# Scan stage of a two-layer decoder on eight cores: one tile for near and far pairs, order of ScalarE's work, and gated loads

## The chip, the cores and the metric

The kernel runs on all 8 cores of one Trainium2 chip. Each pair of cores shares one batch item of four; both cores of a pair compute the first layer for all 512 tokens of the item, and each takes half of the tokens in the second layer. No data passes between the cores. The metric is device time in microseconds (us) of the slowest core.

## The reference, cut to what matters

The change lies in the first block, a selective scan, and in the loads ahead of it. Of the six blocks the rest is named only.

```python
def scan_block(x, W_in, conv_w, conv_b, W_x, A_log, D, W_out):
    xz = einsum('bld,ed->ble', x, W_in)
    x_in, z = split(xz, 2, axis=-1)                 # 256 channels each
    xc = silu(causal_conv4(x_in, conv_w) + conv_b)  # depthwise, 4 taps
    ssm = einsum('bld,ed->ble', xc, W_x)
    Bm, Cm, dt = ssm[..., :64], ssm[..., 64:128], softplus(ssm[..., -1])
    A = -exp(A_log)
    def step(h, inp):                               # over the 512 tokens
        x_t, B_t, C_t, dt_t = inp
        h = exp(A * dt_t) * h + x_t[:, :, None] * (B_t[:, None, :] * dt_t)
        return h, einsum('bds,bs->bd', h, C_t)
    y = scan(step, 0, (xc, Bm, Cm, dt)) + xc * D
    return (y * silu(z)) @ W_out.T

x = layernorm(x + scan_block(x, ...))
x = layernorm(x + memory_block(ctx, x, ...))        # strided convolution, shifts
x = layernorm(x + quantised_ffn(x, ...))            # weights rounded to -1, 0, 1
x = layernorm(x + causal_attention(x, ...))         # 16 heads of 8
x = layernorm(x + cross_attention(x, ctx, mask, ...))
x = layernorm(x + mixture_of_experts(x, ...))       # 8 experts and a shared one
```

## The kernel before

Every engine has a program of its own, written out in order; semaphores join them. Nothing is scheduled by a planner, so each engine's queue is exactly the order of the code.

**Loads.** SP issues the load of `xT` (256 KB), and right behind it eight packs of constants: `pack_conv` (135.5 KB), `pack_bc` (320 KB), `pack_lev` (576 KB), `pack_lmask` (112 KB), `pack_ffn` (768 KB), `pack_out` (384 KB), `pack_cross` (748 KB), `pack_mem` (576 KB), and three small ones. ScalarE issues the load of `w_in` (256 KB) on its own queue.

**Input and convolution.** TensorE multiplies `w_in` with `xT` in four products of 128x512 (L970; c = 0, 1 give x_in, c = 2, 3 give z). ScalarE copies x_in with the last tap (`conv_first`), VectorE adds the other three taps for each of the two channel halves (L677, `conv_done`). ScalarE then applies Silu to both halves of z (`zs`), and only behind them to both halves of the convolution (`xc`). TensorE's products for B, C and dt (L974, L985, L990) and its turns (L978) start at `xc[:, 0]`.

**The scan, as matrix products over four tiles of 128 tokens.** `decays(t)` (L995, L996) and an Exp on ScalarE give the decay factors `dec`; GpSimd multiplies them with B (`bt`, L392), VectorE with C (`decayed(t)`, L703 and L705). `levels(t)` (L1008 to L1016) are small products that give the weights of pairs of tokens: far pairs (64 and 32 apart) into bank 6, near pairs (inside blocks of 32) into banks 0 and 1, several levels side by side. The rest of a tile goes in five steps:

- `far_blocks(t)`, ScalarE: three copies of far blocks into `far`.
- `mixing(t)`, VectorE: masks the near levels (L723, two operations), adds them to `near` (128x32, L727), and spreads `near` into the block diagonal of `mix` with the mask `own_block` (L728).
- `carry(t)`, TensorE: two matmuls on constant data (`keep_warm`, L965), then the state of the tile (L1026); `state(t)`, VectorE, adds it to the one before (L711, L714).
- `outputs(t)`, TensorE, for each channel half: `xdt` with `mix` (L1037), with `far` (L1038), and from the second tile on the carried state (L1040). `skip(t)` on VectorE (L735) and the gate by z on GpSimd (L399) follow.
- `project(t)`, TensorE: the identity times `xtok` (the residual, L1046), then W_out (L1049), added up in banks 7 and 4.

TensorE's order is levels(0), carry(0), a small sum for the weights' scale (L1069), levels(1), outputs(0), levels(2), carry(1), outputs(1), levels(3), project(0), carry(2), outputs(2), project(1), outputs(3), project(2), two products for cross attention (L1088, L1089), project(3). `levels(t)` from the second on waits for VectorE's mask and ScalarE's far copies of the tile before.

**Weights of the FFN.** ScalarE sums the absolute values of three weight matrices (`sizes`), TensorE and VectorE turn the sums into scales (`winv`, L749 and L750), and ScalarE rounds the three in two operations each. These lie between the far copies on ScalarE:

```python
act.wait_ge(winv_ready, 1)
act.wait_ge(pool_set, 4)
for i, (w, q) in enumerate(...):
    far_blocks(i)
    do(wtmp[:], w, ACT.Identity, scale=winv[:, i:i + 1], bias=magic[:, 0:1]).then_inc(w_rounded, 1)
    act.wait_ge(w_rounded, i + 1)
    do(q, wtmp[:], ACT.Sign, bias=magic[:, 1:2]).then_inc(w_quant, 1)
```

VectorE's order in this stage is decayed(0), decayed(1), `bsuf` (L744), mixing(0), decayed(2), state(0), the scales, mixing(1), decayed(3), mixing(2), skip(0), state(1), mixing(3), skip(1), state(2), skip(2), statistics of the first two tiles, skip(3).

Of the kernel before, what the change touches and what calls it, by code (L numbers as in the profile page):

```python
# [16 lines left out]
P = 128  # L17
# [51 lines left out]
    "pack_lmask": ("lmask", "own_block", "identb"),  # L69
# [4 lines left out]
def decoder(nc, a, shapes, out):  # L74
    with ExitStack() as ctx:
# [51 lines left out]
        lmask, own_block, identb = (views[n] for n in PACKS["pack_lmask"])  # L127
# [32 lines left out]
        near = level_mem(NEAR * SMALL, [SMALL])  # L160
        far = level_mem(2 * P, [NT, P])
        mix = mix_mem(NT * P, [NT, P])
# [68 lines left out]
        loaded = {n: sem("ld_" + n) for n in [*PACKS, "x", "w_in", "small"]}  # L231
# [30 lines left out]
        mix_ready = sem("mix_ready")  # L262
        hp_ready = sem("hp_ready")
# [62 lines left out]
        def arrived(engine, *which):  # L326
            for n in which:
                engine.wait_ge(loaded[n], 16)
# [13 lines left out]
        @block.sync  # L342
        def _(sp):
            sp.dma_start(xT[:], a["xT"]).then_inc(loaded["x"], 16)
            for n in ("pack_conv", "pack_bc", "pack_lev", "pack_lmask", "pack_ffn", "pack_out", "pack_cross", "pack_mem"):
                sp.dma_start(packs[n][:], a[n]).then_inc(loaded[n], 16)
            sp.dma_start(mask[:], a["mask"]).then_inc(loaded["small"], 16)
            sp.dma_start(ctx_tok[:], a["ctx_tok"]).then_inc(loaded["small"], 16)
            sp.dma_start(line[:], a["line"]).then_inc(loaded["small"], 16)
            sp.wait_ge(ya_ready, 1)  # L350
            for n in ("pack_att", "pack_sel"):
                sp.dma_start(packs[n][:], a[n]).then_inc(loaded[n], 16)
            for e in range(0, SLICES, 3):
# [12 lines left out]

        @block.gpsimd
        def _(pool):
# [12 lines left out]
            pool.memset(far[:], 0.0).then_inc(pool_set, 1)  # L381
# [58 lines left out]
        def _(act):  # L440
# [3 lines left out]
            act.dma_start(w_in[:], a["w_in"]).then_inc(loaded["w_in"], 16)  # L444
# [3 lines left out]
            for c in range(NC):  # L448
                act.wait_ge(xz_ready, c + 1)
                do(cacc[:, c], bank[c][:], ACT.Identity, scale=conv_w[:, c, TAPS - 1:TAPS],  # L450
                   bias=chan[:, c, 0:1]).then_inc(conv_first, 1)
            for c in range(NC):
                act.wait_ge(xz_ready, NC + c + 1)
                do(zs[:, c], bank[NC + c][:], ACT.Silu).then_inc(z_act, 1)
            for c in range(NC):
                act.wait_ge(conv_done, c + 1)
                do(xc[:, c], cacc[:, c], ACT.Silu).then_inc(xc_ready, 1)
# [37 lines left out]
            def far_blocks(t):  # L495
                act.wait_ge(lev_ready, t + 1)
                for lo, half in ((0, 64), (0, 32), (64, 32)):
                    last = do(far[lo:lo + half, t, lo + half:lo + 2 * half],
                              bank[6][lo:lo + half, lo + half:lo + 2 * half], ACT.Copy)
# [3 lines left out]

            act.wait_ge(winv_ready, 1)
            act.wait_ge(pool_set, 4)
            for i, (w, q) in enumerate(((wg[:], wgq[:]), (wu[:], wuq[:]),
                                        (wd[:].rearrange("p c n -> p (c n)"), wdq[:].rearrange("p c n -> p (c n)")))):
                far_blocks(i)
# [4 lines left out]
            far_blocks(NT - 1)  # L513
# [124 lines left out]
        def _(dve):  # L638
# [79 lines left out]
            def mixing(t):  # L718
                dve.wait_ge(lev_ready, t + 1)
                if t > 0:  # L720
                    dve.wait_ge(mix_ready, t)
                for b, first, end in ((0, 0, NEAR_A), (1, NEAR_A, NEAR)):
# [4 lines left out]
                chain(V.tensor_reduce(near[:], mm[:].rearrange("p l n -> p n l"), AX.X, ALU.add))  # L727
                V.tensor_tensor(tiles(mix[:, t], SMALL), near[:, None].broadcast_to([P, P // SMALL, SMALL]),  # L728
                                own_block[:], ALU.mult).then_inc(mix_ready, 1)
# [228 lines left out]
        def _(pe):  # L958
# [10 lines left out]
            for c in range(2 * NC):  # L969
                mmul(bank[c][:], w_in[:, c * P:(c + 1) * P], xT[:], start=True, stop=True).then_inc(xz_ready, 1)  # L970
# [49 lines left out]
            def carry(t):  # L1020
# [4 lines left out]
                keep_warm(2, 2)  # L1025
                mmul(bank[2][0:DS, 0:DI], bsuf[:, t], xdt[:, t], start=True, stop=True).then_inc(hp_ready, 1)  # L1026

            def outputs(t):
# [15 lines left out]
            def project(t):  # L1044
                dst = bank[(7, 4)[t // 2]][:, t % 2 * P:(t % 2 + 1) * P]
                mmul(dst, ident[:], xtok[:, t], start=True, stop=False)  # L1046
                pe.wait_ge(yg_ready, t + 1)
                for c in range(NC):
                    last = mmul(dst, ya[:, c, t * P:(t + 1) * P], w_out[:, c], start=False, stop=c == NC - 1)  # L1049
# [27 lines left out]
            pe.wait_ge(dec_ready, NT)  # L1077
            arrived(pe, "pack_out")
# [456 lines left out]
```

## Time and profile before

| | us |
|---|---|
| median of 3 runs | 180.76 (178.94 to 181.9) |
| profiled execution, its own time | 179.56 |
| its span, slowest core (core 3) | 177.8 |
| spans of the 8 cores | 174.7 to 177.8 |
| TensorE busy in the span | 150.0 (84%) |
| VectorE, ScalarE, GpSimd busy | 90.3, 72.9, 37.7 |

The profiled execution is one of the kernel's runs, looked at by the hardware profiler. Its span goes from the first to the last instruction of the slowest core; its own time is 1.76 us longer. Start times below count from the start of the span. "PEclk" is the share of TensorE's full clock that was granted. PE is TensorE, PEld its weight loads, DVE is VectorE, ACT ScalarE, POOL GpSimd, SP SyncE. Line numbers are those of the kernel before; ScalarE's operations all carry L442, that of a helper.

### The profile page before, as it was taken

To read this page: it belongs to the slowest core of one execution; us is meant where nothing else is said; L and a number is where in the kernel's file an instruction comes from. 1 tells how busy PE (TensorE), PEld (TensorE's weight loads), DVE (VectorE), ACT (ScalarE), POOL (GpSimd) and SP (SyncE) were. 2 spreads that over 40 slices of the span, in tenths; PEclk is the share of its full clock that TensorE was granted. 3 is DMA by queue.
4 is the path that set the end of the run, shared out by engine and by line. 5 is a ranking of instruction groups with operands and counts; after the bars stand their busy time and mean duration, and the time that the engine had idled before them with its cause. 6 is when DMAs were issued, how large, how long until landed. Compare 5 with 4: busy or idle time off the path is not lost.

```text
span 177.8 us, 2954 instructions; the slowest of 8 cores (174.7 to 177.8 us)
## 1 busy us (share of the span) xinstructions
PE 150.0 (84%) x1112; PEld 95.7 (54%) x1112; DVE 90.3 (51%) x296; ACT 72.9 (41%) x136; POOL 37.7 (21%) x57
## 2 busy tenths in 40 slices
PE   0597983999999799779997797999887899999990
PEld 0235441867864355444243254355455589999980
DVE  0081458445558997665878934033695344121124
ACT  2049591743000455235557525451136148323320
POOL 8000074011463000349103606300200200000002
PEclk9999998599999999999999555599999999999998
DMA  5998000009999400000000000000000000000001
GB/s 117 242 311 291 3 0 4 0 11 322 303 321 390 180 0 4 0 0 0 2 1 7 0 1 4 1 0 4 0 0 0 0 0 6 0 0 0 4 0 30
DMA packets 2728, 11.36 MB, mean 64 GB/s; under 512 B 457, under 2 KB 1049, under 8 KB 2202
## 3 DMA queue, kind: packets, MB, share of 16 engines
q1 hardware_dynamic: 2570, 10.91, 18.7%
q10 hardware_dynamic: 144, 0.26, 0.8%
q8 instruction: 9, 0.15, 0.3%
q14 instruction: 5, 0.04, 0.1%
HBM read 11.02 MB, written 0.13 MB: 63 GB/s over the span
## 4 chain that ended last, share of the span: by engine, by line
PE 61%; DVE 20%; issue 5%; ACT 5%; POOL 4%; DMA 3%; POOLq 0%; DVEq 0%; ACTq 0%
PE bank L1399 9%; PE bank L1381 9%; PE bank L1264 4%; PE bank L970 4%; PE bank L965 3%; DMA w_in<-in_w_in 3%; DVE level_mem L848 3%; PE bank L1217 2%; POOL rstd L385 2%; PE bank L1037 2%; DVE x L660 2%; PE bank L1244 2%; POOL decay_mem L392 2%; DVE stats L649 2%; PE bank L1199 2%
## 5 line engine op out<-in xcount | busy, mean ns | idle before, releaser
L965 PE MATMUL bank<-warm 128*128 128x512 bf16 x91 | 24.0, 400 | 1.2 <-DVE bsuf L744 1.2
L385 POOL TENSOR_TENSOR rstd<-var,minus_half 128x2 f32<-128x2 f32 (+1 forms) x12 | 7.5, 624 | 77.4 <-DVE var L654 77.2
L442 ACT ACTIVATE level_mem<-bank 128x512 f32<-128x512 f32 (+2 forms) x30 | 12.6, 436 | 24.6 <-PE bank L1381 16.9
L848 DVE CUSTOM_DVE_ANT_0 level_mem<-bank,s_pack_sel 128x512 bf16<-128x512 f32 (+1 forms) x32 | 16.9, 554 | 7.7 <-PE bank L1217 7.7
L1399 PEld LDWEIGHTS bank<-experts,level_mem 128*128 128x128 f32 x144 | 18.6, 191 | 1.1 <-ACT level_mem L442 0.2
L1399 PE MATMUL bank<-experts,level_mem 128*128 128x128 f32 x144 | 18.9, 276 | 0.0
L1381 PE MATMUL bank<-x5T,experts 128*128 128x256 f32 x72 | 18.5, 382 | 0.0
L948 DVE SCALAR_TENSOR_TENSOR hq_mem<-bank,gates,hq_mem 128x128 f32<-128x128 f32 x16 | 5.6, 350 | 18.7 <-PE bank L1399 18.7
L442 ACT ACTIVATE decay_mem<-bank 128x896 f32<-128x896 f32 (+1 forms) x12 | 9.7, 821 | 10.6 <-PE bank L1244 9.7
L965 PEld LDWEIGHTS bank<-warm 128*128 128x128 bf16 x91 | 8.7, 102 | 9.9 <-DVE bsuf L744 1.3
L1381 PEld LDWEIGHTS bank<-x5T,experts 128*128 128x128 f32 x72 | 12.4, 191 | 1.5 <-ACT x5T L442 0.5
L970 PE MATMUL bank<-xT,w_in 128*128 128x512 f32 x8 | 6.5, 988 | 6.6 <-DMA w_in<-in_w_in 6.6
L1217 PE MATMUL bank<-chan_mem,conv_mem 48*128 48x512 bf16 (+1 forms) x32 | 9.7, 371 | 1.5 <-DVE smax L848 1.3
L434 POOL TENSOR_TENSOR decay_mem<-decay_mem,s_pack_sel 128x384 int32<-128x384 int32 x6 | 6.0, 997 | 20.8 <-ACT decay_mem L442 20.8
L392 POOL TENSOR_TENSOR decay_mem<-decay_mem,token_mem 128x512 f32<-128x512 f32 x4 | 5.6, 1415 | 18.8 <-ACT decay_mem L442 18.8
L677 DVE SCALAR_TENSOR_TENSOR conv_mem<-bank,s_pack_conv,conv_mem 128x511 f32<-128x511 f32 (+2 forms) x6 | 4.4, 748 | 9.8 <-ACT conv_mem L442 9.6
L1244 PE MATMUL bank<-conv_mem,chan_mem 51*128 51x64 bf16 (+3 forms) x64 | 8.0, 280 | 0.4 <-ACT decay_mem L442 0.4
L442 ACT ACTIVATE chan_mem<-bank,s_pack_att 128x512 bf16<-128x512 f32 x8 | 5.5, 687 | 5.7 <-PE bank L1188 5.6
L970 PEld LDWEIGHTS bank<-xT,w_in 128*128 128x128 f32 x8 | 2.5, 330 | 9.6 <-issue 9.6
L1188 PE MATMUL bank<-token_mem,s_pack_sel 128*128 128x512 bf16 x24 | 6.5, 381 | 1.0 <-DVE token_mem L826 1.0
L1217 PEld LDWEIGHTS bank<-chan_mem,conv_mem 48*128 48x128 bf16 x32 | 2.5, 97 | 7.6 <-issue 5.1
L1244 PEld LDWEIGHTS bank<-conv_mem,chan_mem 51*128 51x128 bf16 x64 | 4.4, 107 | 3.7 <-issue 1.8
(254 smaller groups left out, 280.1 us busy)
## 6 DMA issues: line engine op xcount, KB each, us to landing
experts<-in_w SPq DMA_DIRECT2D x3, 1536.0 KB, 18.7
s_pack_sel<-in_pack_sel SPq DMA_DIRECT2D x1, 1712.0 KB, 10.1
s_pack_ffn<-in_pack_ffn SPq DMA_DIRECT2D x1, 768.0 KB, 10.9
s_pack_cross<-in_pack_cross SPq DMA_DIRECT2D x1, 748.0 KB, 12.8
s_pack_lev<-in_pack_lev SPq DMA_DIRECT2D x1, 576.0 KB, 8.6
s_pack_mem<-in_pack_mem SPq DMA_DIRECT2D x1, 576.0 KB, 13.4
s_pack_out<-in_pack_out SPq DMA_DIRECT2D x1, 384.0 KB, 11.5
s_pack_bc<-in_pack_bc SPq DMA_DIRECT2D x1, 320.0 KB, 7.2
```

Of the source, the lines that this page charges most:

```text
L385: pool.tensor_tensor(rstd[:, k - 1, tt], var[:, k - 1, tt], minus_half[:, tt], ALU.pow).then_inc(rstd_ready[k - 1], 1)
L392: pool.tensor_tensor(bt[:, t], dec[:, t], bs[:, None, t * P:(t + 1) * P].broadcast_to([P, 4, P]), ALU.mult).then_inc(bt_ready, 1)
L442: return nc.scalar.activation(out_, in_, func, **kw)
L848: last = V.tensor_tensor_reduce(out=masked_scores[:, n % 4, lo:lo + keys], in0=dst[:, lo:lo + keys], in1=tri_q[:, T - keys:], scale=1.0, s ...
L965: mmul(bank[free][:], warm[:, 0:P], warm[:], start=True, stop=True)
L970: mmul(bank[c][:], w_in[:, c * P:(c + 1) * P], xT[:], start=True, stop=True).then_inc(xz_ready, 1)
L1188: last = mmul(bank[(0, 7)[p % 2]][:], sel_k[:, p, i], part[0][i][:], start=i == 0, stop=i == 2)
L1217: last = mmul(dst[:, lo:lo + keys], stack_q[at(par), p, u * P:(u + 1) * P], stack_k[at(par), p, 0:keys], start=True, stop=True)
L1244: last = mmul(dst, stack_k[at(par, 3), n, t * P:(t + 1) * P], stack_q[at(par, 3), n, t * OWN:Q], start=True, stop=True)
L1264: last = mmul(bank[(7, 0)[hg]][32 * j:32 * j + 32, t * OWN:Q], vpad[:, t, 4 * g + j], rhs, start=s == 0 and t == 0, stop=s == 1 and t == N ...
L1381: last = mmul(dst[:, c * Q:(c + 1) * Q], experts[:, e, lo:lo + P], x5T[:], start=True, stop=True)
L1399: last = mmul(bank[2 + 2 * (e % 2) + u][:, 0:P], act_h[:, e % 2, c, u * P:(u + 1) * P], experts[:, e, FF + c * P:FF + (c + 1) * P], start= ...
```

## The change

Six edits:

1. SP waits for `xT` to have landed before it issues `pack_bc` and all that stands behind it. `w_in` is loaded in two halves with a semaphore each; the products of z wait for the second.
2. ScalarE applies Silu to `xc[:, 0]` ahead of z, and to `xc[:, 1]` behind z.
3. `mix` and `far` become one tile `mix`, cleared once by GpSimd. The far copies go into it as before. VectorE stops at `near`, now with two buffers; ScalarE copies its four blocks of 32x32 onto the diagonal (`near_blocks`). `outputs(t)` has one product for both; the spreading operation and the constant `own_block` go.
4. The rounding of the FFN's weights, and with it the wait for `winv`, moves behind the far and near copies of all four tiles.
5. The residual's four identity products become two of 256 columns, placed between levels(0) and carry(0).
6. `keep_warm`: three matmuls more ahead of levels(0), one instead of two in each of the three `carry(t)`.

`pack_lmask` shares a semaphore with `pack_lev`, and a wait for either waits for both.

```diff
         def _(sp):
             sp.dma_start(xT[:], a["xT"]).then_inc(loaded["x"], 16)
             for n in ("pack_conv", "pack_bc", "pack_lev", "pack_lmask", "pack_ffn", "pack_out", "pack_cross", "pack_mem"):
+                if n == "pack_bc":
+                    arrived(sp, "x")
                 sp.dma_start(packs[n][:], a[n]).then_inc(loaded[n], 16)
...
-            act.dma_start(w_in[:], a["w_in"]).then_inc(loaded["w_in"], 16)
+            for n, cols_ in (("w_in", slice(0, NC * P)), ("w_z", slice(NC * P, 2 * NC * P))):
+                act.dma_start(w_in[:, cols_], a["w_in"][:, cols_]).then_inc(loaded[n], 16)
...
+            act.wait_ge(conv_done, 1)
+            do(xc[:, 0], cacc[:, 0], ACT.Silu).then_inc(xc_ready, 1)
             for c in range(NC):
                 act.wait_ge(xz_ready, NC + c + 1)
                 do(zs[:, c], bank[NC + c][:], ACT.Silu).then_inc(z_act, 1)
-            for c in range(NC):
-                act.wait_ge(conv_done, c + 1)
-                do(xc[:, c], cacc[:, c], ACT.Silu).then_inc(xc_ready, 1)
+            act.wait_ge(conv_done, NC)
+            do(xc[:, 1], cacc[:, 1], ACT.Silu).then_inc(xc_ready, 1)
...
+            def near_blocks(t):
+                act.wait_ge(near_ready, t + 1)
+                for lo in range(0, P, SMALL):
+                    last = do(mix[lo:lo + SMALL, t, lo:lo + SMALL], near[lo:lo + SMALL, t % 2], ACT.Copy)
+                last.then_inc(mix_ready, 1)
+
+            for t in range(NT):
+                far_blocks(t)
+                near_blocks(t)
             act.wait_ge(winv_ready, 1)
-            act.wait_ge(pool_set, 4)
             for i, (w, q) in enumerate(((wg[:], wgq[:]), (wu[:], wuq[:]),
                                         (wd[:].rearrange("p c n -> p (c n)"), wdq[:].rearrange("p c n -> p (c n)")))):
-                far_blocks(i)
                 do(wtmp[:], w, ACT.Identity, scale=winv[:, i:i + 1], bias=magic[:, 0:1]).then_inc(w_rounded, 1)
...
-            far_blocks(NT - 1)
...
                 if t > 0:
-                    dve.wait_ge(mix_ready, t)
+                    dve.wait_ge(near_ready, t)
...
                 dve.wait_ge(masked, t + 1)
-                chain(V.tensor_reduce(near[:], mm[:].rearrange("p l n -> p n l"), AX.X, ALU.add))
-                V.tensor_tensor(tiles(mix[:, t], SMALL), near[:, None].broadcast_to([P, P // SMALL, SMALL]),
-                                own_block[:], ALU.mult).then_inc(mix_ready, 1)
+                if t >= 2:
+                    dve.wait_ge(mix_ready, t - 1)
+                V.tensor_reduce(near[:, t % 2], mm[:].rearrange("p l n -> p n l"), AX.X, ALU.add).then_inc(near_ready, 1)
...
-                keep_warm(2, 2)
+                keep_warm((1, 1, 1)[t], 2)
                 mmul(bank[2][0:DS, 0:DI], bsuf[:, t], xdt[:, t], start=True, stop=True).then_inc(hp_ready, 1)
...
-                    mmul(dst, xdt[:, t, c * P:(c + 1) * P], mix[:, t], start=True, stop=False)
-                    last = mmul(dst, xdt[:, t, c * P:(c + 1) * P], far[:, t], start=False, stop=t == 0)
+                    last = mmul(dst, xdt[:, t, c * P:(c + 1) * P], mix[:, t], start=True, stop=t == 0)
...
-                mmul(dst, ident[:], xtok[:, t], start=True, stop=False)
                 pe.wait_ge(yg_ready, t + 1)
...
             last.then_inc(gsuf_ready, 1)
+            pe.wait_ge(dec_ready, 1)
+            keep_warm(3, 2)
             pe.wait_ge(xdt_ready, NT)
             pe.wait_ge(c_ready, 1)
             levels(0)
+            arrived(pe, "pack_out")
+            pe.wait_ge(dec_ready, NT)
+            for half in range(2):
+                mmul(bank[(7, 4)[half]][:, 0:2 * P], ident[:], xtok[:, 2 * half:2 * half + 2].rearrange("p n c -> p (n c)"),
+                     start=True, stop=False, skip_group_check=True)
             carry(0)
```

## Rows read from the trace of the kernel before

**Rows 1.** Cores view: span and mean granted clock of the slowest core.

```profile
core 3: 177.8 us, clock 0.928
```

**Rows 2.** Chain that ended last, in order: start us, us, what.

```profile
0.74 5.71 DMA w_in<-in_w_in
...
6.58 6.51 PE bank L970 x8
...
48.20 0.70 PE bank L1049 x4
```

**Rows 3.** The same chain inside the scan, TensorE's pieces at both clocks.

```profile
33.05 0.43 PE bank L1038 x2
...
35.47 0.90 PE bank L965 x2
...
37.36 0.22 PE bank L1038 x2
...
39.90 0.42 PE bank L1046 x2
```

**Rows 4.** Windows, core 3: stretch, length, busy PE, PEld, DVE, ACT, POOL, PEclk, DMA share, GB/s.

```profile
0.74:6.44 5.70, 0.00 (x0) 0.00 (x0) 0.00 (x0) 1.28 (x1) 3.67 (x12) 1.00 0.73 164
...
31.14:36.10 4.96, 4.96 (x118) 3.81 (x118) 2.50 (x9) 3.93 (x11) 0.00 (x0) 0.50 0.00 0
36.10:48.90 12.80, 12.80 (x126) 9.59 (x126) 6.49 (x23) 3.58 (x7) 3.61 (x5) 1.00 0.70 221
...
97.00:114.50 17.50, 14.91 (x119) 7.34 (x117) 8.37 (x32) 8.01 (x14) 7.05 (x10) 0.52 0.01 2
```

**Rows 5.** Windows, core 4, up to its first products.

```profile
0.74:5.30 4.56, 0.89 (x1) 0.50 (x2) 0.00 (x0) 1.28 (x1) 3.68 (x12) 1.00 0.76 215
```

**Rows 6.** ScalarE's timeline: start us, us, line, operation, count, idle before and releaser.

```profile
13.61 1.22 ACT L442 ACTIVATE chan_mem<-conv_mem 128x512 f32<-128x512 f32 x2
...
19.06 0.21 ACT L442 ACTIVATE dts<-btok 128x4 f32<-128x4 f32 x1 [1.24 <-DVE btok L686]
...
30.51 0.49 ACT L442 ACTIVATE level_mem<-bank 64x64 f32<-64x64 f32 x3 [4.02 <-DVE winv L750]
31.02 0.81 ACT L442 ACTIVATE wtmp<-s_pack_ffn,magic,winv 128x512 f32<-128x512 f32 x1
31.87 0.72 ACT L442 ACTIVATE wgq<-wtmp,magic 128x512 bf16<-128x512 f32 x1
```

**Rows 7.** VectorE's timeline, same columns.

```profile
9.62 4.54 DVE L677 SCALAR_TENSOR_TENSOR conv_mem<-bank,s_pack_conv,conv_mem 128x511 f32<-128x511 f32 x6 [9.62 <-ACT conv_mem L442]
...
28.12 0.49 DVE L727 TENSOR_REDUCE level_mem<-level_mem 128x32 f32<-128x192 f32 x1
28.64 0.39 DVE L728 TENSOR_TENSOR mix_mem<-level_mem,s_pack_lmask 128x128 f32<-128x128 f32 x1
```

**Rows 8.** TensorE's timeline, same columns.

```profile
14.37 1.95 PE L974 MATMUL bank<-chan_mem,s_pack_bc 128*128 128x512 f32 x4 [1.30 <-ACT chan_mem L442]
...
27.81 0.61 PE L965 MATMUL bank<-warm 128*128 128x512 bf16 x2 [1.22 <-DVE bsuf L744]
...
31.14 0.64 PE L1008 MATMUL bank<-decay_mem 64*64 64x64 f32 x4 [1.84 <-ACT level_mem L442]
...
58.96 0.39 PE L1127 MATMUL bank<-wgq,xqT 128*128 128x512 bf16 x1 [0.57 <-ACT xqT L442]
```

**Rows 9.** GpSimd's timeline, same columns.

```profile
45.85 0.70 POOL L385 TENSOR_TENSOR rstd<-var,minus_half 128x2 f32<-128x2 f32 x1 [0.51 <-DVE var L654]
47.39 0.73 POOL L399 TENSOR_TENSOR level_mem<-level_mem,chan_mem 128x256 f32<-128x256 f32 x1 [0.84 <-DVE level_mem L735]
```

**Rows 10.** DMA issues of the page: KB each, us from issue to landing.

```profile
s_pack_ffn<-in_pack_ffn SPq DMA_DIRECT2D x1, 768.0 KB, 10.9
...
s_pack_mem<-in_pack_mem SPq DMA_DIRECT2D x1, 576.0 KB, 13.4
...
s_pack_bc<-in_pack_bc SPq DMA_DIRECT2D x1, 320.0 KB, 7.2
```

More of the change, by code:

```diff
@@ L68 @@
     "pack_cross": ("c_q", "c_bq", "c_k", "c_v", "c_o", "rows", "hmask", "vmask", "wgate", "before", "ctx4"),
-    "pack_lmask": ("lmask", "own_block", "identb"),
+    "pack_lmask": ("lmask", "identb"),
     "pack_sel": ("tri_q", "live_k", "live_bits", "sel_k", "sel_q"),
@@ L126, in decoder @@
         c_q, c_bq, c_k, c_v, c_o, rows, hmask, vmask, wgate, before, ctx4 = (views[n] for n in PACKS["pack_cross"])
-        lmask, own_block, identb = (views[n] for n in PACKS["pack_lmask"])
+        lmask, identb = (views[n] for n in PACKS["pack_lmask"])
         tri_q, live_k, live_bits, sel_k, sel_q = (views[n] for n in PACKS["pack_sel"])
@@ L159, in decoder @@
         mm = level_mem(0, [NEAR, SMALL])
-        near = level_mem(NEAR * SMALL, [SMALL])
-        far = level_mem(2 * P, [NT, P])
-        mix = mix_mem(NT * P, [NT, P])
+        near = level_mem(NEAR * SMALL, [2, SMALL])
+        mix = level_mem(2 * P, [NT, P])
         hst = sb("hst", [DS, NT - 1, DI])
@@ L229, in tiles @@
             return t.rearrange("p (a n) -> p a n", n=n)
-        loaded = {n: sem("ld_" + n) for n in [*PACKS, "x", "w_in", "small"]}
+        loaded = {n: sem("ld_" + n) for n in [*PACKS, "x", "w_in", "w_z", "small"] if n != "pack_lmask"}
+        loaded["pack_lmask"] = loaded["pack_lev"]
         experts_loaded = sem("experts_loaded")
@@ L262, in decoder @@
         mix_ready = sem("mix_ready")
+        near_ready = sem("near_ready")
         hp_ready = sem("hp_ready")
@@ L327, in arrived @@
             for n in which:
-                engine.wait_ge(loaded[n], 16)
+                engine.wait_ge(loaded[n], 32 if n in ("pack_lev", "pack_lmask") else 16)
         def at(par, extra=0):
@@ L380, in _ @@
                     pool.memset(vpad[:, :, 8 * hg + 4 * s:8 * hg + 4 * s + 4, 16 + s:17 + s], 1.0).then_inc(pool_set, 1)
-            pool.memset(far[:], 0.0).then_inc(pool_set, 1)
+            pool.memset(mix[:], 0.0).then_inc(pool_set, 1)
             def rstd_of(k, half, tt):
@@ L497, in far_blocks @@
                 for lo, half in ((0, 64), (0, 32), (64, 32)):
-                    last = do(far[lo:lo + half, t, lo + half:lo + 2 * half],
+                    last = do(mix[lo:lo + half, t, lo + half:lo + 2 * half],
                               bank[6][lo:lo + half, lo + half:lo + 2 * half], ACT.Copy)
@@ L969, in _ @@
             for c in range(2 * NC):
+                if c == NC:
+                    arrived(pe, "w_z")
                 mmul(bank[c][:], w_in[:, c * P:(c + 1) * P], xT[:], start=True, stop=True).then_inc(xz_ready, 1)
@@ L1045, in project @@
                 dst = bank[(7, 4)[t // 2]][:, t % 2 * P:(t % 2 + 1) * P]
-                mmul(dst, ident[:], xtok[:, t], start=True, stop=False)
                 pe.wait_ge(yg_ready, t + 1)
                 for c in range(NC):
-                    last = mmul(dst, ya[:, c, t * P:(t + 1) * P], w_out[:, c], start=False, stop=c == NC - 1)
+                    last = mmul(dst, ya[:, c, t * P:(t + 1) * P], w_out[:, c], start=False, stop=c == NC - 1,
+                                skip_group_check=True)
                 last.then_inc(res_ps[0], 1)
@@ L1076, in _ @@
             levels(3)
-            pe.wait_ge(dec_ready, NT)
-            arrived(pe, "pack_out")
             project(0)
```

## The prediction

> **What bounds the kernel now.** I read the spans of the cores first [rows 1]: the slowest takes 177.8 us of the execution's own 179.56, and that execution lies 1.2 us under the median of 180.76. I work on the span of core 3 and take what comes off it from the median. Then the chain that ended last, in order [rows 2]. The reader is to see four stretches in it. First a load: nothing computes until `w_in` lands, 5.71 us after its issue at 0.74. Then the input product: eight passes (a float32 product is two) take 6.51 us, about 0.81 each. The later product of the same 512 columns takes 1.95 for four with the tail of the last [rows 8], about half as much per pass, so L970 runs at TensorE's lower clock although no drop is recorded yet. Then the scan's front, which passes from TensorE over ScalarE, GpSimd and VectorE. Last, the scan's back: from 31.14 to 48.90 TensorE is busy without a gap, 4.96 of 4.96 us at a granted clock of 0.50 and 12.80 of 12.80 at 1.00 [rows 4]. The timelines give the idle time between these stretches: 1.30 us before L974, for `xc` [rows 8]; 1.22 before the first `keep_warm` of carry(0), for `bsuf`; 1.84 before levels(1), for a far copy of ScalarE, which itself sat 4.02 us for `winv` [rows 6, 8]. From 48.90 on nothing is edited but what the scan leaves late.
>
> **The gate on the loads (edit 1).** The gate saves transfers that run beside `xT` and `w_in`. When `w_in` had landed on core 3, 5.70 us at 164 GB/s had moved 935 KB; on core 4, 4.56 at 215 moved 980 KB [rows 4, 5]. The two inputs are 512 KB; with `pack_conv` and `pack_bc` they make 967. So the inputs ended when about 950 KB had moved, with other packs' bytes among them. With the gate 648 KB are in flight (`xT`, `w_in`, `pack_conv`). The bytes came mostly after 2 us, 935 in about 4.4 us; 648 at that rate take 3.1, so landing comes 1.3 us sooner. The ends are 0 (the inputs had their share anyway) and 1.4; I take 1.0, since fewer transfers may move less per us. The price: SP issues `pack_bc` at about 5.5 in place of 1.7, and seven packs and three small loads behind it. `pack_bc` took 7.2 us to land in a crowd [rows 10], which by itself gives 12.7 for an L974 that would like to start at 12.1; alone at the head it should take less than `w_in`'s 5.7 [rows 2], so 11 at the latest. `pack_ffn` landed 10.9 after its issue with 2,423 KB of packs and inputs ahead or in it; now 1,776 KB from the gate on. At the same bytes per us it lands near 15.2, and ScalarE wants it at 15.4. It is covered by a hair; if it is late by a microsecond, ScalarE has none to spare (next part). Sum: -1.0.
>
> By the Trainium skill's "DMA: Bandwidth & Descriptors", section on queues, rings and completion order, each DMA engine takes descriptors of one queue in ring order and takes turns between queues. By that rule `xT` stands ahead of every pack on SP's queue and `w_in` shares only by halves, so the gate would save nothing and the sum would be 1.0 smaller. The rows say 935 and 980 KB where the rule alone would say 512; the rule of the same section that an increment lands only after earlier writes of that engine, across queues, does not close that distance, so the rows decide.
>
> **Silu order (edit 2).** VectorE's six taps run from 9.62 for 4.54 us, so half 0 is ready at 11.9, and a Silu costs 0.61 (1.22 for two) [rows 6, 7]. `xc[:, 0]` is there at 12.5, before TensorE leaves L970 at 13.09 [rows 2]. The idle 1.30 before L974 goes. z's first Silu moves back by under 0.5, hidden. `xc[:, 1]` ends at 14.2 + 0.6 = 14.8 as before, and TensorE has 1.95 us of L974 first, until 15.0. Behind it `btok` comes 1.3 sooner, and ScalarE, idle 1.24 before `dts` [rows 6], is just free. Sum: -1.3, nothing if ScalarE's sums wait for `pack_ffn` by that much.
>
> **Weights behind the scan (edit 4).** ScalarE was idle from 26.5 to 30.5; it now copies far(0) there in 0.49. The mask of tile 0 is ready before the reduction at 28.12 [rows 7]. TensorE ended its work at 31.14 - 1.84 = 29.30, and one `keep_warm` less brings levels(1) to 29.0. Sum: -2.1. The rounding, 3 x (0.81 + 0.72 and gaps) = 4.7 us [rows 6], now starts behind near(3), near 34.6 in the new time, and ends near 39.3, with a table load of 1.28 (ScalarE's one operation in the first of [rows 4]) behind it. The FFN's first product, which needs it, stood at 58.96 [rows 8] and comes at 50. Covered by 10 us; uncovered it would cost its 4.7. `kcol`, queued behind it on ScalarE, is wanted only when x1 is done, at 42.
>
> **One tile, fewer products (edits 3, 5, 6).** TensorE loses in 31.14 to 48.90:
> - L1038: 0.43 for each of two pairs at the lower clock, 0.22 for each of six at the upper [rows 3]: 2.2.
> - L1046: three times 0.42 and a last 0.22: 1.5. The two wide products that replace them (about 0.9 us) lie in the wait for `bsuf`, idle 1.22 [rows 8], at no cost; without that cover 0.9.
> - `keep_warm`: 0.45 (half of 0.90 [rows 3]) and, at the upper clock, half of that: 0.7.
> - The clock. It stood at 0.50 for 4.96 us [rows 4], after TensorE had been idle for 1.22 and 1.84 us. Both gaps close or are filled. What is left in that stretch is 4.96 - 0.86 - 0.45 = 3.65 us, half of it at the full clock: 1.8. From below 0, if the clock falls anyway.
>
> That is 6.2. Back come new waits. VectorE gives up the spreading (0.3 to 0.4 each [rows 7]) and ScalarE takes four copies of 32x32; three far copies take 0.49 [rows 6], so four take 0.65 and `mix` is ready some 0.3 later than before. levels(t+1) of 0.9 us and a carry cover it from tile 1 on. Before levels(2) TensorE waits some 0.3, for mixing(1) stands behind decayed(2), state(0) and the scales on VectorE. The larger wait is the end: once TensorE is ahead, project(3) hangs on skip(3) (0.6), then GpSimd's 0.73, with the 0.70 of `rstd` for the first half ahead of it [rows 9]. Before, TensorE filled that time; now about 1.3 stay open. So 6.2 - 1.6 = 4.6. The three `keep_warm` before levels(0) push it by 0.2, which the wait for `bsuf` hides.
>
> **Sum.** 1.0 + 1.3 + 2.1 + 4.6 = 9.0. In steps: L970 starts at 5.6, L974 at 12.1, levels(1) at 26.7, and L1049's last pair, which ended at 48.90, ends at 39.9. What follows keeps its length. 179.56 - 9.0 = 170.6 for such an execution, 180.76 - 9.0 = 171.8 for the median.
>
> **Rivals.**
> - *The clock falls in the scan all the same* (chance 0.22). For it: levels(0) is many tiny products, and TensorE still waits before levels(2) and at the end. Against: only stretches behind real gaps fell. It gives back 1.8: 173.6.
> - *The gate gives nothing* (0.12), as the ring rule has it: 1.0 is missing, 172.8. With the lower clock as well 174.6.
> - *`pack_bc` lands late* (0.08). Its place is the wait ahead of L974. It is issued 3.8 us later, and the last of the packs took 13.4 us to land [rows 10]. Each us past 12.1 is added. Up to 17.5 the kernel stays over 2% faster, from 21.1 it is slower than before, and from 24.7 by over 2%, that is 19 us after its issue. With 13.4 it lands at 18.9: 178.6. Against it: it has the queue to itself. I give 0.05 to within 2% and 0.03 to slower.
> - *The later low stretch grows.* From 97.0 to 114.5 the clock is 0.52 with TensorE 14.91 us busy [rows 4]. Work there is unchanged, but comes 9 us earlier. A stretch longer by 3 us costs 1.3; I put that in the range.
>
> The forecast itself has 0.58.
>
> **Range.** The likeliest case alone is 170.3 to 173.3. The clock and the gate both against me give 174.6, the later stretch 1.3 more, 176. From below: 1.4 for the gate, and tail waits of 0.5 in place of 1.6, give 170.3, and a short later stretch 169. So 169.0 to 176.0. About 2% is what a measurement of this kernel can tell from no change, 3.6 us: all but the late `pack_bc` and 0.01 of combined mishaps are faster than that. Faster 0.91, within 2% 0.06, slower 0.03.
>
> **What the changed profile would show.** Right: the first L970 at 5.6 or sooner with under 700 KB moved; no idle time before L974; far(0) on ScalarE right behind levels(0) and no wait for `winv`; a granted clock of 1.00 through the scan; TensorE with small gaps from levels(1) on, for VectorE, and one of about 1 us before the last project; `kcol` not waiting for the rounding. Wrong: L974 or ScalarE's sums waiting for a pack; half a clock from 25 to 35; `outputs(t)` waiting for ScalarE's near copies; the FFN's first product waiting for `w_quant`.

## The result and the profile after

The changed kernel takes 173.05 us (median of 4 runs) beside 180.25 for the kernel before; the ratio is 0.9587, with a 95% interval of 0.948 to 0.9693. One of the four, 188.05 us, had the cores of one die disturbed and stands outside the ratio, though not outside the median. By the ratio the kernel is 7.4 us faster (the two medians differ by 7.2), where 9.0 were forecast, and 173.05 lies in the range of 169.0 to 176.0. The profiled execution took 172.22 us.

The cores view of the changed kernel, its slowest and its fastest core:

```profile
core 6: 166.7 us, clock 0.969
core 7: 170.4 us, clock 0.934
```

Its chain that ended last, in order (start us, us, what); it is core 7's and answers to [rows 2]:

```profile
0.74 4.87 DMA w_in<-in_w_in
...
5.75 6.51 PE bank L983 x8
12.26 1.72 PE bank L987 x4
...
26.92 0.40 PE bank L1021 x4
...
38.02 0.62 DVE level_mem L746 x2
...
38.71 0.73 POOL level_mem L402
...
39.49 0.73 PE bank L1060 x4
...
65.93 1.36 PE bank L1188 x8
67.29 1.81 PE bank L1192 x2
...
70.56 0.89 POOL token_mem L417
```

L983 is the input product (L970 before), L987 is L974, L1021 at 26.92 is the start of levels(1) (L1008), L1060 is L1049. The forecast had 5.6, 12.1, 26.7, and 39.9 for the end of project(3); the chain shows 5.75, 12.26, 26.92 and 40.22. So 48.90 became 40.22 and 8.7 of the 9.0 us are there, 0.8 of them because core 7 starts its first product that much sooner than core 3 did before. At the end of the span 7.4 are left (177.8 to 170.4). The 1.3 between are lost in one place, the turns of x3 (L1188) and the key product (L1192) of the attention; the section on the reasons comes back to it, and to what the mean of the eight cores shows.

ScalarE's timeline, core 7, answers to [rows 6]:

```profile
17.01 0.21 ACT L445 ACTIVATE dts<-btok 128x4 f32<-128x4 f32 x1
...
24.71 0.49 ACT L445 ACTIVATE level_mem<-bank 64x64 f32<-64x64 f32 x3 [0.40 <-PE bank L1029]
26.48 0.94 ACT L445 ACTIVATE level_mem<-level_mem 32x32 f32<-32x32 f32 x4 [1.28 <-DVE level_mem L740]
...
34.75 0.81 ACT L445 ACTIVATE wtmp<-s_pack_ffn,magic,winv 128x512 f32<-128x512 f32 x1
...
39.55 1.28 ACT L525 ACT_TABLE_LOAD   x1
```

`dts` has no idle time before it any more: ScalarE's own sums now set that moment. The far copies no longer wait for `winv`. The four near copies take 0.94 us in place of the 0.65 I had put down. The rounding starts at 34.75 and ends by 39.55, 10 us before the FFN's first product, as forecast.

Windows of core 7 (columns as in [rows 4]), up to the landing of the inputs and around the attention's first products:

```profile
0.74:5.30 4.56, 0.00 (x0) 0.00 (x0) 0.00 (x0) 1.28 (x1) 3.67 (x12) 1.00 0.47 142
...
64.00:68.00 4.00, 3.24 (x13) 2.34 (x14) 1.22 (x5) 0.98 (x2) 0.71 (x1) 0.76 0.00 0
68.00:72.00 4.00, 3.54 (x16) 2.13 (x14) 2.16 (x4) 1.26 (x3) 1.37 (x2) 0.81 0.00 0
```

Two of the loads behind the gate (KB, us from issue to landing), which answer to [rows 10]:

```profile
s_pack_ffn<-in_pack_ffn SPq DMA_DIRECT2D x1, 768.0 KB, 8.3
...
s_pack_bc<-in_pack_bc SPq DMA_DIRECT2D x1, 320.0 KB, 5.2
```

By 5.30 us 648 KB had moved on core 7 (142 GB/s over 4.56 us), and the clock is at 0.76 and 0.81 from 64 to 72 us, where TensorE turns and multiplies x3.

### The profile page after: what moved, and what is told of

Read it like the earlier page. It is cut to its first block, busy times and chain, and to the rows that moved or that the text cites. A ratio compares the mean times of both kernels' runs of the same rounds, so it can differ in the third digit from the quotient of the medians.

```text
span 170.4 us, 2925 instructions; the slowest of 8 cores (166.7 to 170.4 us)
## 1 busy us (share of the span) xinstructions
PE 147.9 (87%) x1092; PEld 93.5 (55%) x1092; DVE 88.8 (52%) x292; ACT 76.6 (45%) x152; POOL 37.8 (22%) x57
## 4 chain that ended last, share of the span: by engine, by line
PE 65%; DVE 19%; issue 5%; POOL 4%; DMA 3%; ACT 2%; POOLq 0%; DVEq 0%; ACTq 0%
PE bank L1416 10%; PE bank L1398 9%; PE bank L1281 4%; PE bank L983 4%; PE bank L976 4%; DVE level_mem L859 3%; DMA w_in<-in_w_in 3%; PE bank L1234 2%; PE bank L1261 2%; POOL rstd L388 2%; PE bank L1008 2%; DVE x L671 2%; PE bank L1216 2%; DVE stats L660 2%; PE bank L1050 2%
## 5 line engine op out<-in xcount | busy, mean ns | idle before, releaser
L445 ACT ACTIVATE decay_mem<-bank 128x896 f32<-128x896 f32 (+1 forms) x12 | 9.7, 821 | 10.6 <-PE bank L1261 9.6
L983 PE MATMUL bank<-xT,w_in 128*128 128x512 f32 x8 | 6.5, 987 | 5.7 <-DMA w_in<-in_w_in 5.7
L983 PEld LDWEIGHTS bank<-xT,w_in 128*128 128x128 f32 x8 | 2.5, 327 | 8.8 <-issue 8.8
```

The lines of the kernel that those rows point to most:

```text
L445: return nc.scalar.activation(out_, in_, func, **kw)
```

## The experiments

The slowest of eight cores is decided partly by chance, as the runs below show. So the table gives four numbers for each run: the ratio to the kernel before on the same chip with its interval, the mean of the eight cores' spans over the undisturbed runs, and two means over the eight cores of the profiled execution: the start of the first input product, and the time from there to the last matmul of project(3). That last column, which ends at that matmul's start, is the length of the scan's stage, free of the loads. The kernel before was 0.6 us shorter beside e4 to e7 than beside e0 to e3, so what e4, e5 and e6 cost against the changed kernel may be some 0.6 us more than the mean spans show.

| run | ratio | mean span | first product | from there to the last of project(3) |
|---|---|---|---|---|
| before | 1 | 176.4 (175.8 beside e4 to e7, 176.6 beside e8 to e11) | 5.24 | 41.7 |
| changed | 0.9587 (0.948 to 0.9693) | 168.4 | 4.76 | 34.2 |
| e0 changed again | 0.9561 (0.9426 to 0.9696) | 168.4 | 4.96 | 34.2 |
| e1 no gate | 0.9592 (0.9501 to 0.9682) | 168.7 | 5.29 | 34.2 |
| e2 old Silu order | 0.9581 (0.9518 to 0.9644) | 169.2 | 5.16 | 34.6 |
| e3 rounding between | 1.0116 (1.0069 to 1.0164) | 177.1 | 4.98 | 43.5 |
| e4 keep_warm as before | 0.9694 (0.962 to 0.9768) | 169.0 | 4.98 | 35.0 |
| e5 residual as before | 179.9 beside 179.85 us, no interval | 171.2 | 4.98 | 37.4 |
| e6 two tiles | 0.9741 (0.9659 to 0.9823) | 170.3 | 5.06 | 35.9 |
| e7 rounding alone | 0.9957 (0.9905 to 1.0009) | 174.6 | 5.62 | 40.6 |
| e8 gap filled | 0.9554 (0.9502 to 0.9606) | 168.5 | 5.25 | 34.4 |
| e9 late projects | 0.9626 (0.9551 to 0.9701) | 169.6 | 4.85 | 33.9 |
| e10 both | 0.9606 (0.9553 to 0.9659) | 169.5 | 4.99 | 34.1 |
| e11 between, filled | 0.9707 (0.9643 to 0.9771) | 171.8 | 5.16 | 37.6 |

**e0, the changed kernel again.**

> The changed kernel once more, as the measure for the others of this chip. Theory (a low stretch of the clock in the key and query products of the attention, by chance of the core, makes the slowest core): time near 172 to 173 us, mean of the eight spans near 168.2, and the slowest core is one whose granted clock fell near 66 us. Rival (the 1.3 us that are missing from the forecast are a fixed cost of the change behind the scan): every core has them, and the slowest core shows no low clock there.

The same time again, and half the theory. In the two profiles of the changed kernel five of the 16 cores (3 and 7; 2, 4 and 6) have a short stretch of low clock near 66 us, the others none. Core 6 is one of them and the slowest, with 169.8; but core 3, without it, has 169.5, and core 4, with it, 168.2.

**e1, no gate.**

```diff
-                if n == "pack_bc":
-                    arrived(sp, "x")
```

> SP no longer waits for xT; the rest is the changed kernel. Theory (packs behind xT share its transfer): the mean over the cores of the first product's start goes back from 4.7 to about 5.2 us, single cores to 6.5, and the time rises by 0.5 to 1.0 us. Rival (within a queue transfers go in order, so the gate saves nothing): first products start as in the changed kernel, the time is the same.

0.3 us in the mean span and in the first product; the ratio can't tell it from nothing. The start alone says a little more: the eleven profiles with the gate have means of 4.76 to 5.25, 5.01 on average, and the three without (before, e1, e7) 5.24, 5.29 and 5.62. The theory's direction stands, with 0.3 to 0.4 us; its size does not.

**e2, Silu of z first.**

```diff
-            act.wait_ge(conv_done, 1)
-            do(xc[:, 0], ...).then_inc(xc_ready, 1)
             for c in range(NC): ...   # z
-            act.wait_ge(conv_done, NC)
-            do(xc[:, 1], ...).then_inc(xc_ready, 1)
+            for c in range(NC):
+                act.wait_ge(conv_done, c + 1)
+                do(xc[:, c], ...).then_inc(xc_ready, 1)
```

> ScalarE applies Silu to z first and to both halves of xc behind it, as before; the rest is the changed kernel. Theory: TensorE is idle 1.3 us ahead of the products of B and C again, all that follows is 1.3 later, time +1.3 us. Rival (ScalarE's sums of weights are as late and set the pace): at most +0.3.

Between the two, and it depends on the core. The idle 1.30 us ahead of the products of B and C are back on all eight, but the scan's stage grows by 0.4 only. (The mean span grows by 0.8; the rest of it lies in later starts and in the short low stretch near 66 us, which six cores have here and three in e0.) Core 3 and core 0 of e2, the input product and ScalarE's `dts`:

```profile
6.05 6.22 PE L982 MATMUL bank<-xT,w_in 128*128 128x512 f32 x8 [6.05 <-DMA w_in<-in_w_in]
18.25 0.21 ACT L445 ACTIVATE dts<-btok 128x4 f32<-128x4 f32 x1 [0.97 <-DVE btok L696]
```

```profile
4.17 5.10 PE L982 MATMUL bank<-xT,w_in 128*128 128x512 f32 x8 [4.17 <-DMA w_in<-in_w_in]
15.44 0.21 ACT L445 ACTIVATE dts<-btok 128x4 f32<-128x4 f32 x1
```

On core 3 the input product takes 6.22 us, and `dts` waits 0.97 us for TensorE's work and comes 12.20 us after the first product. On core 0 the input product takes 5.10 us, `dts` waits for nothing and comes after 11.27, and in the changed kernel (e0, core 0) it is 11.27 too. So ScalarE's own work ahead of `dts`, a table load and the sums, sets 11.27, and the old order costs only what TensorE is later than that.

**e3, the rounding between the copies.**

```diff
-            for t in range(NT):
-                far_blocks(t)
-                near_blocks(t)
             act.wait_ge(winv_ready, 1)
             for i, (w, q) in enumerate(...):
+                far_blocks(i)
+                near_blocks(i)
                 do(wtmp[:], w, ...)
...
+            far_blocks(NT - 1)
+            near_blocks(NT - 1)
```

> The wait for winv and the rounding of the three weights stand between the copies of the tiles on ScalarE again; the rest is the changed kernel. Theory (sum of the forecast): levels(1) waits for winv, near 29 in place of 26.9 us, TensorE idle for 2 us, +2.1, and if the clock falls behind that gap as before another 1.8: +2.1 to +3.9. A second price, not in the forecast: a tile's copies (0.49 and 0.94) and its rounding (1.53) fill ScalarE for 3.0 us a tile, about TensorE's own length of a tile, so outputs(t) may wait for near copies as well, up to +1. Rival (the end of the scan is bound by latency from VectorE and GpSimd and hides it): under +1.

The edit does more than put edit 4 back. In the kernel before only far copies stood behind the rounding; here the near copies, which outputs(t) waits for, stand there as well. Far more than any of the prices expected: 8.7 us in the mean span (177.1 to 168.4), and the kernel is slower than the one before. Windows of core 2, its slowest (TensorE's busy time is the first number after the length):

```profile
26.00:30.00 4.00, 2.04 (x9) 1.23 (x11) 3.11 (x9) 0.67 (x4) 2.06 (x2) 1.00 0.01 4
30.00:34.00 4.00, 2.50 (x112) 2.06 (x112) 1.65 (x5) 3.78 (x14) 0.00 (x0) 0.68 0.00 2
34.00:38.00 4.00, 3.53 (x26) 2.07 (x14) 1.89 (x6) 3.81 (x11) 0.72 (x1) 0.50 0.07 8
38.00:42.00 4.00, 3.64 (x62) 2.59 (x63) 1.41 (x5) 2.11 (x9) 0.61 (x1) 0.50 0.92 291
42.00:46.00 4.00, 4.00 (x13) 2.72 (x12) 1.08 (x3) 1.08 (x1) 0.12 (x1) 0.50 0.97 294
46.00:50.00 4.00, 4.00 (x15) 3.10 (x14) 1.78 (x9) 0.00 (x0) 1.61 (x3) 0.50 0.99 310
```

TensorE is half idle from 26 to 34, the clock falls, and it is at 0.50 up to 50 us, 16 us on end, long after the waits for ScalarE are over. The low stretch lasts 10 to 24 us on the eight cores of e3, and 7 to 10 us in the kernel before, where it was back at 1.00 from 36.1 us on, on core 3 [rows 4].

**e11, the same with the gaps filled.** The first `keep_warm` stands in the wait for `winv`, the second in the wait for the far copies of the next tile.

```diff
+            keep_warm(9, 3)
             levels(1)
             outputs(0)
+            keep_warm(5, 5)
             levels(2)
```

> The kernel with the rounding between the copies (8.65 us slower in the mean span than the changed one), with nine keep_warm ahead of levels(1) and five ahead of levels(2), in TensorE's waits for ScalarE. Theory (most of those 8.65 us are the clock, that falls behind the gaps and stays at 0.50 for up to 25 us): the granted clock stays at 1.00 in the scan, the last product of project(3) comes near 42 in place of 48.5 us, and what is left, 2 to 4 us, is the waiting itself. Rival (ScalarE's 3.0 us a tile set the pace): the clock is up and the last product still comes at 45 us or later.

The same windows of core 2:

```profile
26.00:30.00 4.00, 3.95 (x70) 2.24 (x69) 2.00 (x9) 3.10 (x11) 0.00 (x0) 1.00 0.00 0
30.00:34.00 4.00, 3.52 (x68) 2.38 (x67) 2.06 (x7) 3.78 (x15) 0.72 (x1) 1.00 0.06 12
```

No core's clock falls in the scan. The stage takes 37.6 us, against 43.5 in e3 and 34.2 in e0; the mean span 171.8 against 177.1 and 168.4. So of the 8.7 us of e3, 5.3 are the clock and 3.4 the waiting itself, within the few tenths by which chips and starts differ. Fourteen matmuls that compute nothing take 5.3 us off.

**e5, the residual in project(t).**

```diff
             def project(t):
+                mmul(dst, ident[:], xtok[:, t], start=True, stop=False)
                 pe.wait_ge(yg_ready, t + 1)
...
             levels(0)
-            for half in range(2):
-                mmul(bank[(7, 4)[half]][:, 0:2 * P], ident[:], ...)
             carry(0)
```

> The four identity products of the residual stand in project(t) again; the rest is the changed kernel. Theory of the forecast: project(0), (1), (2) each take 0.42 us more on the path, and the last 0.22 lies in TensorE's wait for GpSimd (idle 0.41 in the changed kernel): +1.2 us at the end of the scan. A second price: without them TensorE is idle 1 us more between levels(0) and carry(0), and if the clock falls for that, +2 to +4. Rival (hidden by waits for VectorE): under +0.5.

179.9 us, as slow as before, and not for the matmuls. Core 0, windows of one us:

```profile
24.00:25.00 1.00, 0.10 (x12) 0.00 (x0) 1.00 (x1) 0.48 (x3) 1.00 (x2) 1.00 0.07 16
25.00:26.00 1.00, 0.86 (x3) 0.29 (x3) 0.96 (x5) 0.03 (x1) 1.00 (x1) 1.00 0.03 8
26.00:27.00 1.00, 1.00 (x50) 0.88 (x52) 0.97 (x2) 0.88 (x4) 0.21 (x1) 1.00 0.00 0
```

Core 5, the same columns:

```profile
23.00:24.00 1.00, 0.13 (x14) 0.01 (x1) 1.00 (x1) 0.48 (x3) 1.00 (x2) 1.00 0.06 16
24.00:25.00 1.00, 0.83 (x3) 0.29 (x3) 0.96 (x5) 0.01 (x1) 1.00 (x1) 1.00 0.02 8
25.00:26.00 1.00, 1.00 (x41) 0.86 (x40) 0.97 (x3) 0.90 (x4) 0.23 (x1) 0.79 0.00 0
```

Both have the same gap, TensorE busy 0.10 and 0.13 of 1 us after levels(0). On core 0 the clock stays up and the span is 171.1. On core 5 it falls in the 26th us, has a mean of 0.60 from 20 to 50, and the span is 177.4. Three cores of eight fell (3, 5, 6). On the five others the stage takes 34.7, only 0.5 more than in e0; on the three 38.6, 43.5 and 43.4. So the two wide products are worth 0.5 us as work, and 4 to 9 us on a core whose clock they hold. In the three other runs of e5, too, one or two cores are 7 to 10 us longer than the mean of the rest, and not the same ones each time.

**e4, `keep_warm` as before.**

```diff
-            pe.wait_ge(dec_ready, 1)
-            keep_warm(3, 2)
...
-                keep_warm((1, 1, 1)[t], 2)
+                keep_warm(2, 2)
```

> The three keep_warm ahead of levels(0) are gone and each carry(t) has two again; the rest is the changed kernel. Theory (the closed gaps hold the clock by themselves): granted clock 1.00 through the scan, +0.2 to +0.5 us for the two further matmuls in carry(1) and carry(2), at most 0.2 less ahead of levels(0). Rival (the three matmuls hold the clock over the small products of levels(0)): the clock falls to 0.50 in 24 to 34 us on most cores and the last product of project(3) comes 1.5 to 3 us later.

The theory, at a higher price than the 0.2 to 0.5 us expected: no core's clock falls in the scan, and 0.8 us more in the stage, 0.6 in the mean span. The three matmuls ahead of levels(0) are not what holds the clock.

**e6, two tiles.**

```diff
-                    last = mmul(dst, xdt[...], mix[:, t], start=True, stop=t == 0)
+                    mmul(dst, xdt[...], mix[:, t], start=True, stop=False)
+                    last = mmul(dst, xdt[...], far[:, t], start=False, stop=t == 0)
```

> ScalarE still copies near and far blocks, but into two tiles, and outputs(t) has the product with each again; the rest is the changed kernel (one more tile is cleared at the start by GpSimd). Theory: eight pairs of passes at 0.22 us come back on the path, +1.3 to +1.8 us at the end of the scan. Rival (TensorE waits for VectorE and GpSimd anyway): under +0.5.

+1.7 in the stage, +1.9 in the mean span, the clock at 1.00: eight times 0.22, all of it on the path. This undoes the half of edit 3 that lies on TensorE; the near copies stay on ScalarE.

**e7, edit 4 alone on the kernel before.**

```diff
-            act.wait_ge(pool_set, 4)
+            for t in range(NT):
+                far_blocks(t)
             act.wait_ge(winv_ready, 1)
             for i, (w, q) in enumerate(...):
-                far_blocks(i)
```

> The kernel before with edit 4 alone: all far copies first, the wait for winv and the rounding behind them. Theory A (additive, sum of the forecast): levels(1) starts 1.8 us sooner and the clock stays up or recovers, 1.8 to 3.6 us less than before, the other edits make the rest. Theory B (edit 4 with the clock is what counts, since putting the rounding back into the changed kernel cost 10 us): 4 us or more less than before. Theory C (the edits need each other): TensorE stays idle for bsuf, the clock falls at 28 us as before, and less than 2 us is gained.

Theory C. 1.2 us in the mean span (175.8 to 174.6), and a ratio that can't be told from 1. The clock falls behind the wait for `bsuf` on all eight cores, as it did before, mostly for 7 us. One core (4), windows:

```profile
24.00:28.00 4.00, 2.12 (x58) 1.09 (x58) 3.63 (x10) 1.75 (x7) 3.08 (x2) 0.90 0.02 6
28.00:32.00 4.00, 4.00 (x67) 3.44 (x66) 3.12 (x10) 0.48 (x3) 0.00 (x0) 0.50 0.00 0
32.00:36.00 4.00, 3.67 (x66) 2.36 (x67) 2.09 (x7) 0.48 (x3) 0.73 (x1) 0.74 0.02 4
```

**e8, the gap before the turns of x3 filled.**

```diff
             arrived(pe, "pack_att")
-            keep_warm(9, 7)
+            keep_warm(13, 7)
```

> The changed kernel with 13 in place of 9 keep_warm ahead of the turns of x3, which fills most of TensorE's 0.95 us of waiting near 64 us. Theory (the low stretch of 3.4 us at 66 us on some cores comes from the waits in front of it and makes the slowest core): no core has a low clock in 62 to 74 us, single cores are 1.5 us shorter, the time falls by 0.5 to 1 us. Rival (it follows from something else, or the fall is made up for by the long low stretch from 85 us on): cores still fall, or the time stays within 0.3 us.

The low stretch at 66 us is gone from all eight cores, and the time is the same within the interval: the rival. Windows of core 7, here the slowest too, with a span of 171.2 us:

```profile
64.00:68.00 4.00, 3.57 (x20) 2.04 (x17) 1.92 (x9) 0.98 (x2) 0.85 (x2) 1.00 0.00 0
...
88.00:92.00 4.00, 3.42 (x21) 1.86 (x21) 1.98 (x11) 2.00 (x3) 0.82 (x2) 0.50 0.01 4
...
104.00:108.00 4.00, 4.00 (x34) 1.76 (x26) 0.00 (x0) 1.68 (x3) 1.41 (x2) 0.50 0.02 6
```

What this core has is a late start, 6.5, 2.3 us behind the earliest, and a late low stretch that runs to 108 without a break. Core 1 started as late, its stretch ended sooner, and its span is 169.8.

**e9, project(1) behind outputs(3); e10, with e8.**

```diff
             outputs(2)
-            project(1)
             outputs(3)
+            project(1)
             project(2)
```

The first two tiles' statistics move behind skip(3), and their `rstd` behind GpSimd's last gate.

> The changed kernel with outputs(3) ahead of project(1) on TensorE, skip(3) ahead of the first two tiles' statistics on VectorE, and GpSimd's gate of the last tile ahead of their rstd. Theory (after outputs(3) the scan's end is a chain of 0.62 on VectorE, 0.73 on GpSimd and 0.73 on TensorE, and project(1) fits under it): the last product of project(3) comes 0.6 us sooner, the time falls by 0.4 to 0.6. Rival (the statistics and rstd of the first half, now later, are on the path of the next layer): the last product comes sooner and the time stays.

> Both of the two before together. If they act in different places, their gains add: 1.0 to 1.5 us less than the changed kernel. If the slowest core is set by the low stretch from 85 us on alone, less than 0.5.

The rival, and worse: the last product comes 0.3 sooner, the mean span is 1.2 us longer. TensorE's timeline of core 0 in e9, at the turn that needs x1 of the third tile:

```profile
42.78 0.25 PE L1117 MATMUL bank<-s_pack_bc,x 32*128 32x32 f32 x1 [1.01 <-DVE x L670]
```

It waits 1.01 us, where the changed kernel waits 0.16 (at 42.50). Behind that longer gap two of eight cores (2 and 5) fell to the low clock for 7 us between 42 and 51, in e10 three (1, 4, 5). No run beat the changed kernel by more than the intervals allow.

## Why the prediction came out as it did

**Where the gain lies, on the mean of the eight cores.** The profiled executions of before and of the changed kernel, in us (`dts` is ScalarE's first operation on `btok`):

| stretch | before | changed | forecast less | measured less |
|---|---|---|---|---|
| to the first product | 5.24 | 4.76 | 1.0 | 0.5 |
| from there to `dts` | 11.97 | 11.27 | 1.3 | 0.7 |
| from there to the last matmul of project(3) | 29.70 | 22.93 | 6.7 | 6.8 |
| from there to the end | 129.44 | 129.22 | 0 | 0.2 |

The two terms ahead of the scan's products were each about half of the forecast, the scan itself came as forecast, and behind it nothing is lost on average. That is 8.2 of 9.0 in these profiles, and 8.0 in the mean spans of all the runs (176.4 to 168.4).

**The scan's schedule held.** From levels(1) to the end of project(3) the forecast had 13.2 us, and the chain has 26.92 to 40.22, 13.3. `winv` is waited for no more, the rounding is covered, `pack_ffn` lands in time (8.3 us after its issue, at 15.05, where 15.2 was forecast), and ScalarE reads it at 15.51. The clock stands at 1.00 from 20 to 44 us on all eight cores of both profiles.

**That its total held is partly luck.** In this stretch the sum had savings of 6.2 and new waits of 1.6. The chain went from 17.76 (31.14 to 48.90) to 13.30 us, 4.5 less, but TensorE waits once only, for 0.41 us, ahead of project(3). So the savings were 4.9, and two errors of 1.2 to 1.3 us cancelled:

```profile
39.49 0.71 PE L1060 MATMUL bank<-s_pack_out,level_mem 128*128 128x128 f32 x4 [0.41 <-POOL level_mem L402]
```

One of the savings that came short is the residual's product (L1046): 0.42 each in the chain of before. But from the start of project(0) to that of the `keep_warm` behind it are 0.77 us before (core 3) and 0.55 after (core 7). So each product is worth 0.22, and four some 0.9 and not 1.5. In e5 0.4 of that fills the wait for GpSimd, which leaves the 0.5 measured there.

```profile
39.83 0.49 PE L1046 MATMUL bank<-s_pack_out,s_pack_bc 128*128 128x128 f32 x2
...
40.60 0.59 PE L965 MATMUL bank<-warm 128*128 128x512 bf16 x2
```

```profile
32.70 0.71 PE L1060 MATMUL bank<-s_pack_out,level_mem 128*128 128x128 f32 x4
33.25 0.38 PE L976 MATMUL bank<-warm 128*128 128x512 bf16 x1
```

Another is the clock's 1.8, for which I halved all that ran at 0.50. The small products don't halve: from the start of levels(1) to that of outputs(0) are 1.12 us before (31.14 [rows 8] to 32.26, clock 0.50) and 0.84 after (26.85 to 27.69, clock 1.00).

```profile
32.26 0.79 PE L1037 MATMUL bank<-mix_mem,token_mem 128*128 128x128 f32 x2
```

```profile
26.85 0.47 PE L1021 MATMUL bank<-decay_mem 64*64 64x64 f32 x4
...
27.69 0.71 PE L1050 MATMUL bank<-level_mem,token_mem 128*128 128x128 f32 x4
```

**The step that failed is the price of the clock.** The first rival, the clock falling in the scan all the same, was to give back the term of 1.8 us: 173.6. The runs show that a fall in the changed schedule costs far more. In e5 it is 4 to 9 us on each core that falls, and the kernel is at 179.9 us, though the products put back are 0.5 us of work; in e3 it is 5.3 of 8.7 us (e11). Had the clock fallen, the time could have come out above the range. For the same reason the edits can't be priced one by one. Undone singly, for edits 1 to 6 as far as the runs undo them, they cost 0.3, 0.8, 1.9, 8.7, 2.8 and 0.6 us in the mean span, 15.1 together, where all six gain 8.0; and the rounding alone gives 1.2 (e7), where its term was 2.1.

**Terms that were off in size.** The gate: 1.0 forecast, 0.5 in the profiles and 0.3 in e1. I misread [rows 5]: core 4's first product starts at 4.41, and the window runs 0.89 us on. Up to 4.41:

```profile
0.74:4.41 3.67, 0.00 (x0) 0.03 (x1) 0.00 (x0) 1.28 (x1) 3.61 (x12) 1.00 0.58 197
```

That is 723 KB and not 980. Over the eight cores of before 723 to 975 had moved by the first product, 831 on average, 760 in e1, and with the gate 626 to 663 (the 648 KB of loads are 663 in the rates' units of 1,000 bytes). So the gate saved some 180 KB against before and 110 against e1, not 300. The rate fell too: 188 GB/s up to the first product on the mean of the eight cores before, 165 and 161 in the two profiles of the changed kernel. I had named that and allowed a quarter; e1, without the gate, has 170, so that fewer transfers in flight cause it is not shown. The ring rule, "DMA: Bandwidth & Descriptors" of the Trainium skill, section on queues, rings and completion order, would have no gain at all; the runs have 0.3 to 0.5, between it and me.

The Silu order: 1.3 forecast, 0.7 on the mean of the cores. It was right for core 3 of before, whose `dts` came 12.48 us after its first product (11.26 on core 7 after). But its input product took 6.51 us; on the eight cores of before it took 5.1 to 6.6, and where it was short the old order cost nothing. Core 6 of before:

```profile
5.54 5.13 PE L970 MATMUL bank<-xT,w_in 128*128 128x512 f32 x8 [5.54 <-DMA w_in<-in_w_in]
```

```profile
16.81 0.21 ACT L442 ACTIVATE dts<-btok 128x4 f32<-128x4 f32 x1
```

`dts` has no idle time before it and comes 11.27 us after the first product, as in the changed kernel. I worked on core 3, which had the latest start of the eight as well (6.58).

**The near copies** take 0.94 us for four of 32x32, not 0.65; they are covered. By the Trainium skill's "ScalarE: Activation LUTs", section What ACT_TABLE_LOAD costs, an operation with immediate scale takes 186 ns and 0.833 per column, with 93 overlapped: an estimate of 0.6 for four. The trace has 0.24 us each where source and target lie in SBUF.

**The 1.3 us behind the scan.** On core 7 of the changed kernel the clock fell behind a wait of 0.95 us for x3. The turns (L1188) took 1.36 and the two passes of the key product (L1192) 1.81 us on the chain; on the chain of the kernel before it was 0.84 and 1.05:

```profile
74.60 0.84 PE bank L1171 x8
75.44 1.05 PE bank L1175 x2
```

That is 1.3, and what follows is as far apart as before. It is shown for this core. The kernel before had the same wait of 0.95 us there, and the clock of core 3 stayed up behind it; of its eight cores one fell, of the changed kernel's two and three. It is not what sets the time in general: with that gap filled (e8) no core falls there and the time stays.

**The rivals.** The low clock in the scan did not happen in the changed kernel, in no core of two profiles; e3, e5, e7 show that it was one edit away. `pack_bc` landed 5.2 us after its issue, at 10.6, ahead of 12.1. The later low stretch did not grow; it moved with the work, from 94 to 115 before to 85 to 107, over all cores. Why it is broken in the middle on some cores of the changed kernel and on none of the kernel before is left open.

## What to carry to other kernels

Close TensorE's gaps as a set and price them by the clock: a gap of one us between stages can cost eight (e5), and on a part of the cores only, so look at every core's granted clock and not at the slowest's chain alone. A wait read on the slowest core is that core's: take the mean over the cores for what an edit is worth, and end a window where the thing that you count ends. When an edit is worth something only because it fills such a gap, dummy matmuls in the same place tell the clock's share from the wait's. Moving work off one engine's wait is worth checking on the next consumer: e9 brought the scan's end forward and the layer behind it back.

## What the runs showed that I had not expected

- A low clock can outlast the gaps ahead of it by far. In e3 TensorE was busy 3.5 to 4.0 of 4 us from 34 to 50 us and the granted clock stayed at 0.50, 1.2 of 2.4 GHz, throughout; in the kernel before it was up again at 36.1 on core 3 [rows 4]. What ends a low stretch is not shown. The Trainium skill's "TensorE: Matmul & The Clock Gate", section What's actually happening, says that activity releases the throttle; these 16 us of busy records at the lower level show that it can take long.
- The same gap, 0.10 and 0.13 us busy in 1 us, let the clock fall on three cores of eight and not on five (e5). What decides which cores fall is left open. The slowest core is then decided by it, and the median of a kernel with such a gap is that of its unlucky cores: mean span 171.2, slowest 178.6 on average.
- Start times of the first product differ by 1.2 to 2.4 us between the cores of one execution, with the gate and without.
